# GpSimd instead of VectorE makes the second layer's rotary tables and split weights

### What does this kernel compute?

```python
def _layer(x, wqkv, qs, ksc, wo, lg, lb, w1, b1, w2, b2):
    h = shift_token(x)
    qkv = h @ wqkv
    q, k, v = jnp.split(qkv, 3, axis=-1)
    q, k, v = (to_heads(q), to_heads(k), to_heads(v))
    q = l2norm(q) * qs
    k = l2norm(k) * ksc
    q, k = rotary_xpos(q, k)
    o = local_attention(q, k, v)      # windows of 64, with the window before
    x = x + o.transpose(0, 2, 1, 3).reshape(b, n, INNER) @ wo
    ...                               # norm, gated MLP
    return x
for l in range(DEPTH):                # DEPTH = 2
    x = _layer(x, wqkv[l], q_scale[l], k_scale[l], ...)
...
x = x + 0.5 * ffn(_layernorm(x), ...)
x = x + attn(_layernorm(x), ...)
x = x + 0.5 * ffn(_layernorm(x), ...)
```

### Which lines change?

GpSimd makes what VectorE made. The four tiles of the tables come in one piece after GpSimd's part of step (0, 0, 0). The weights come in three pieces of 512 columns, one each after steps (0, 0, 1), (0, 0, 2) and (0, 0, 3). VectorE goes from step (0, 0, 3) directly to its loop. `next_tables` and `w_next` are semaphores of their own for the new writer; the number of elements computed is the same.

```diff
--- before.py
+++ after.py
@@ -254,6 +254,7 @@
         xt_ps = sem("xt_ps")
         scaled = sem("scaled")
         tables_done = sem("tables_done")
+        next_tables = sem("next_tables")
         folded = sem("folded")
         w_ps = sem("w_ps")
         w_done = sem("w_done")
@@ -263,6 +264,7 @@
         hi_done = sem("hi_done")
         h_ready = sem("h_ready")
         w_hi = sem("w_hi")
+        w_next = sem("w_next")
         w_split = sem("w_split")
         qk_done = sem("qk_done")
         qkv_done = sem("qkv_done")
@@ -1539,7 +1541,7 @@
                 k = j % 2
                 dve.wait_ge(qn_done, n + 1)
                 if isinstance(b, int) and n in (0, 16):
-                    dve.wait_ge(tables_done, L + 1)
+                    dve.wait_ge(next_tables if L else tables_done, 1)
                 if late(t, 1):
                     dve.wait_ge(qr_done, n)
                     dve.wait_ge(kr_done, n)
@@ -1651,7 +1653,7 @@
             def split_w(l):
 
                 V.tensor_copy(wqkv_s[:, l, :].bitcast(FR), wq_in[:, l, :]).then_inc(w_hi, 1)
-                dve.wait_ge(w_hi, l + 1)
+                dve.wait_ge(w_hi, 1)
                 V.tensor_tensor(wq_low[:, l, :].bitcast(FR), wq_in[:, l, :], wqkv_s[:, l, :],
                                 ALU.subtract).then_inc(w_split, 1)
 
@@ -1936,10 +1938,6 @@
                             weights()
                         if L == 0 and j == 1:
                             fold()
-                    if L == 0:
-                        tables(1)
-                        dve.wait_ge(rest_loaded, 16 * len(load_rest))
-                        split_w(1)
                     with dve.Fori(1, BATCH) as b:
                         for j in range(4):
                             step(L, b, j)
@@ -2000,7 +1998,7 @@
                 (L, b, j), n = t, num(t)
                 pool.wait_ge(qn_done, n + 1)
                 if isinstance(b, int) and n in (0, 16):
-                    pool.wait_ge(tables_done, L + 1)
+                    pool.wait_ge(next_tables if L else tables_done, 1)
                 if late(t, 1):
                     pool.wait_ge(qr_done, n)
                     pool.wait_ge(kr_done, n)
@@ -2076,13 +2074,37 @@
                 P.memset(kT, 0.0)
                 P.memset(v_s[:, 3, :], 0.0).then_inc(zeroed, 1)
 
+            def second_tables():
+
+                pool.wait_ge(first_loaded, 16 * len(load_first))
+                for j in range(TILES):
+                    cos, sin = (CS[:, o - C_KEPT + 128 * j:o - C_KEPT + 128 * j + 128]
+                                .rearrange("p (c d) -> p c d", c=2) for o in (C_COS, C_SIN))
+                    P.tensor_tensor(cosT[:, 1, j, :, :], cos, qks[:, 1, :, :], ALU.mult)
+                    for half in range(2):
+                        d, e = slice(32 * half, 32 * half + 32), slice(32 - 32 * half, 64 - 32 * half)
+                        last = P.tensor_tensor(sinT[:, 1, j, :, d], sin[:, :, d], qks[:, 1, :, e], ALU.mult)
+                last.then_inc(next_tables, 1)
+
+            def second_weights(c):
+
+                if c == 0:
+                    pool.wait_ge(rest_loaded, 16 * len(load_rest))
+                w = slice(INNER * c, INNER * c + INNER)
+                P.tensor_copy(wqkv_s[:, 1, w].bitcast(FR), wq_in[:, 1, w]).then_inc(w_next, 1)
+                pool.wait_ge(w_next, c + 1)
+                last = P.tensor_tensor(wq_low[:, 1, w].bitcast(FR), wq_in[:, 1, w], wqkv_s[:, 1, w], ALU.subtract)
+                if c == 2:
+                    last.then_inc(w_split, 1)
+
             def first_slot(j):
 
                 if j == 0:
                     pool.wait_ge(vecs_ps, 1)
                     pool.wait_ge(w_ps, 1)
                     pool.wait_ge(masks_done, 1)
-                    pool.wait_ge(tables_done, 2)
+                    pool.wait_ge(tables_done, 1)
+                    pool.wait_ge(next_tables, 1)
                     pool.wait_ge(w_split, 2)
                 pool.wait_ge(hi_done, min(18 + j, 20))
                 pool.wait_ge(qr_done, 16 + j)
@@ -2113,6 +2135,10 @@
                 for L in (2 * block_no, 2 * block_no + 1):
                     for j in range(4):
                         step(L, 0, j)
+                        if L == 0 and j == 0:
+                            second_tables()
+                        if L == 0 and j > 0:
+                            second_weights(j - 1)
                         if L == 1:
                             first_slot(j)
                     with pool.Fori(1, BATCH) as b:
```

### What did one profiled run look like?

One profiled execution on the slowest core, in us unless ns is written; L12 is line 12 of the kernel. 1 busy time (PEld: TensorE's weight loads), 2 busy tenths in 40 slices (PEclk: granted clock), 3 DMA queues, 4 the chain that ended last, 5 costly groups with the idle time before them and its releaser, 6 DMA issues. The chain is left out here.

```text
span 1049.7 us, 23561 instructions
## 1 busy us (share of the span) xinstructions
PE 943.6 (90%) x8231; PEld 642.6 (61%) x8231; DVE 795.0 (76%) x1378; ACT 689.3 (66%) x1848; POOL 488.4 (47%) x485
## 2 busy tenths in 40 slices
PE   6679999999999998998988986799999999999986
PEld 3567667676766765444544434576767667676754
DVE  4798879787887875677776754897878879787864
ACT  3467777777778774346654554677777777777854
POOL 3456556384645533133332234464646556374610
PEclk8899999999999999979998998999999999999999
DMA  7101000010001003020303000000101000010011
GB/s 224 30 22 29 20 22 20 21 32 22 22 20 30 20 20 96 7 91 3 92 3 92 3 2 11 21 23 20 30 20 30 22 21 22 21 30 20 20 31 31
DMA packets 30203, 34.46 MB, mean 33 GB/s; under 512 B 5511, under 2 KB 21175, under 8 KB 30135
## 3 DMA queue, kind: packets, MB, share of 16 engines
q1 hardware_dynamic: 28663, 33.04, 12.0%
q10 hardware_dynamic: 1152, 0.52, 0.2%
q0 software_dynamic: 320, 0.01, 0.0%
HBM read 6.10 MB, written 1.05 MB: 7 GB/s over the span
## 5 line engine op out<-in xcount | busy, mean ns | idle before, releaser
L1210 ACT ACTIVATE arena<-PS,arena 128x128 f32<-128x128 f32 x512 | 182.0, 375 | 118.4 <-DVE arena L1577 118.4
L2011 POOL TENSOR_TENSOR arena<-arena,sinT 128x512 f32<-128x512 f32 x128 | 190.4, 1509 | 116.6 <-DVE arena L1532 116.5
L2030 POOL TENSOR_TENSOR arena<-arena 128x1024 f32<-128x1024 f32 x64 | 121.9, 1905 | 91.3 <-DVE arena L1585 91.3
L644 PE MATMUL PS<-arena 128*64 128x128 f32 x1024 | 128.7, 280 | 23.4 <-ACT arena L1191 21.8
L644 PEld LDWEIGHTS PS<-arena 128*64 128x64 f32 x1024 | 113.1, 139 | 54.5 <-ACT arena L1191 46.9
L2024 POOL TENSOR_TENSOR arena<-arena 128x256 f32<-128x256 f32 x64 | 71.0, 1109 | 135.4 <-DVE arena L1546 131.4
L646 PE MATMUL PS<-arena 128*64 128x128 f32 x1024 | 128.7, 280 | 0.0
L646 PEld LDWEIGHTS PS<-arena 128*64 128x64 f32 x1024 | 113.1, 139 | 0.0
L1577 DVE TENSOR_REDUCE arena<-PS 128x4 f32<-128x512 f32 x128 | 87.9, 687 | 32.7 <-PE PS L646 31.8
L1210 ACT ACTIVATION_READ_ACCUMULATOR arena<-PS,arena 128x1 f32 x512 | 109.2, 213 | 0.0
L600 PE MATMUL PS<-wqkv_s,h_in 128*128 128x512 f32 x192 | 92.8, 483 | 13.0 <-DVE h_in L1514 12.0
(11 more groups left out here) (203 smaller groups left out, 2141.3 us busy)
## 6 DMA issues: line engine op xcount, KB each, us to landing
arena<-arena SPq DMA_DIRECT2D x128, 128.0 KB, 2.3
arena<-nsq SPq DMA_DIRECT2D x72, 128.0 KB
arena<-in_L_ffn_wqkv_dram SPq DMA_DIRECT2D x2, 768.0 KB, 7.6
arena<-constants_dram SPq DMA_DIRECT2D x1, 768.0 KB, 7.6
arena<-arena SPq DMA_DIRECT2D x48, 4.0 KB, 1.8
out_dram<-arena SPq DMA_DIRECT2D x3, 256.0 KB, 2.3
w_s<-in_L_ffn_w_dram SPq DMA_DIRECT2D x1, 682.0 KB, 7.9
arena<-in_L_attn_x_dram ACTq DMA_DIRECT2D x8, 64.0 KB, 3.6
```

The lines of the kernel that those rows point to most:

```text
L644: mm(o[0:64].rearrange("p (a c) -> p a c", a=2), qz[:, h, 0:64], split, start=False, stop=h % 4 == 3)
L1210: last = A(p_s[:, k, h, :], sc_ps[:, h * 128:(h + 1) * 128], ACT.Exp, bias=nmax[:, k, h:h + 1], accum_out=den[:, k, h:h + 1])
L2011: last = P.tensor_tensor(rs[:, 512 * c:512 * c + 512].rearrange("p (h a d) -> p h a d", h=HEADS, a=2), swapped, sinT[:, L % 2, j, c, :].re ...
L2030: P.tensor_tensor(p_s[:, k, :, :], p_s[:, k, :, :], rden[:, k, :].rearrange("p (h o) -> p h o", o=1).broadcast_to((128, HEADS, 128)), ALU. ...
```

### How fast was the old version?

| | before |
|---|---|
| median of 3 runs | 1051.83 us (1051.56 to 1053.73) |
| the profiled execution | 1052.23 us, span 1049.7 us |
| TensorE (PE) busy | 943.6 us, 90% of the span |
| VectorE (DVE) busy | 795.0 us, 76% |
| ScalarE (ACT) busy | 689.3 us, 66% |
| GpSimd (POOL) busy | 488.4 us, 47% |
| mean granted TensorE clock | 0.971 of full speed |

### What did the forecast say?

VectorE was taken to set the pace where the change acts; a gain of 4.56 us less about 0.4 us for collisions made about 4.2 us, so 1047.6 us was forecast, with a range of 1045.6 to 1050.2 us.

### Did it help?

The edit saved 0.87% of the run time.

The changed kernel took 1041.15 us (median of 4 runs, 1039.39 to 1043.39) against 1051.69 us (4 runs, 1050.54 to 1053.73): ratio 0.9913, 95% interval 0.9888 to 0.9938. In a second session the medians were 1040.76 us (6 runs) and 1051.3 us (29 runs): ratio 0.990, interval 0.987 to 0.993.

The account below looks back on a forecast made before the run.

Parts of the forecast that it names:

- the size of the term: Between the batches: without VectorE's piece, TensorE's product starts at about 62.1 us, held by its own transposes, 4.56 us earlier.
- would gain about as much: Between the batches: ScalarE, idle 7.22 us before its exponentials, gains about as much as TensorE's 4.56 us.
- the shift: After the batch change: engines run in lockstep from step to step, so the 4.56 us shift lasts to the end.
- The price at the start: At about 15 to 20 us: GpSimd's table operations run beside VectorE's split of first-layer weights, costing 0.3 to 0.6 us.
- GpSimd's high parts would slip to 60.7 us: Before the next two tiles: high parts slip from 57.91 to about 60.7 us, still before TensorE is free at 62.1 us.

### Why was the prediction wrong?

The prediction was a faster kernel, by 4.2 us, at 1047.6 us with a range of 1045.6 to 1050.2 us. The kernel took 1041.15 us against 1051.69 us: the direction was right, the size too small by more than half.

**The main cause: VectorE's piece between the batches held the whole pipeline, because VectorE paced it.** The piece (the second layer's tables and split weights) kept VectorE from 59.62 to 66.33 us. Without it the distance between VectorE's sums of squares of two neighbouring steps there, the marks, fell from 15.40 to 9.35 us, by 6.05 us. That is the largest part of the gain of about 10 us and the only large one that every trace repeats (15.40 and 15.40 us with the piece, 9.35 and 9.15 us without). In the kernel before, VectorE was idle for only 0.67 of these 15.40 us. With its 6.71 us of work gone, the distance shrank by that length, less about 0.6 us: 0.55 us in which VectorE now waited for GpSimd's rounded high parts, and small overlaps. With only the tables put back between the batches, a piece of 4.3 us, it was 12.78 us and the kernel took 1044.61 us.

**The step that failed is the size of the term.** The prediction named VectorE as the engine that sets the pace, but then took the gain to be TensorE's idle time, 4.56 us, ended by TensorE's own transposes, and said that ScalarE "would gain about as much". TensorE's product did come 4.81 us earlier, counted from the mark, near the forecast; but TensorE did not pace this place. ScalarE's exponentials waited 7.22 us for the row maxima that stood behind the piece on VectorE, and this wait fell to 1.19 us: 6.03 us, which is the gain at this place. With the changed kernel started 5 us late, with only the tables put back, and with VectorE doing the work elsewhere, the wait fell by 6.15, 2.44 and 6.15 us and the distance by 6.24, 2.62 and 6.34 us. Both idle times stood in the timeline of the kernel before, and the wrong one was taken for the gain. That TensorE had room is shown directly: with 30 spare products on TensorE its first real product came 1.9 us later, counted from the mark, and the distance between the marks grew by only 0.27 us, from 15.40 to 15.67 us. This step accounts for 1.5 us of the miss. The larger part, 4 to 5 us, comes from the rest of the run, which the prediction put at nothing when it expected the shift alone to last to the end (see the last part of this section).

**That the shift would last was right.** From 72 to 400 us the changed kernel kept a lead of 5.0 us over the kernel before, to 0.03 us.

**The price at the start was right.** Forecast were 0.3 to 0.6 us, measured 0.44 us (0.31 us in a second trace): TensorE's wait before its first product grew from 3.31 to 3.75 us, VectorE's cast from 0.96 to 1.28 us, and a pair of GpSimd's table operations from 0.59 to 2.82 us. The Trainium skill, "SBUF — State Buffer", section "SBUF: two separate sides", says that a GpSimd operation and a VectorE one in a two-port mode or with two SBUF inputs take a shared pair of ports one instruction at a time, and that the other engine blocks fully. The rows are in line with it: a cast of 0.96 us took 1.98 us beside GpSimd's products when VectorE kept the work and did the split behind step (0, 0, 1). The forecast that GpSimd's high parts would slip to 60.7 us also held (60.83 us), but its price was put at nothing because TensorE would not be free before 62.1 us. VectorE waited 0.55 us for them, and as VectorE set the pace, that came off the gain.

**The half clock behind the idle time was cheap; at other places it was not.** TensorE was granted half clock (1.2 instead of 2.4 GHz) from 66.7 to 70.1 us, right after its idle 4.5 us, and its product took 0.77 us there. Keeping TensorE busy with 17 spare products nearly up to the real one gave full clock, but moved the next mark by only 0.17 us (15.40 to 15.23 us), and the kernel took 1049.33 us, ratio 0.9995 (0.997 to 1.0019). The Trainium skill, "TensorE: Matmul & The Clock Gate", section "Terms", puts the penalty of such a stretch at its length times the missing share of the clock. By that figure the estimate is 1.7 us for 3.4 us. At this place the measurement decides: 0.17 us, as VectorE and not TensorE was waited for. At two other places the nine traces of this case (both kernels and the variants of them) come nearer to that estimate. From VectorE's last sum of squares to the end they took 53.42 to 53.66 us in the five with a half-clock stretch of 3.4 us that ended at least 6 us before the end, and 51.77 to 51.86 us in the four without one. The step from the mark of (0, 0, 2) to that of (0, 0, 3) took 10.08 to 10.24 us in the five with 3.4 us at half clock in it, and 8.81 to 8.82 us in the four with none. So one such stretch went with 1.3 to 1.9 us there. During the one at 1015.6 us TensorE was busy for all 3.40 us and VectorE for 0.69 us.

**The engine that took the work did not matter, the place did.** With VectorE doing all of it, but the tables at about 15 us and the weights behind step (0, 0, 1), the distance between the marks was 9.06 us, as short as with GpSimd. That kernel took 1046.69 us. Its split now collided with GpSimd, so that its step took 13.02 us instead of 11.42 us, and its mean granted clock was 0.9706 against 0.9736 for the changed kernel; a part of the difference is not explained.

**What the prediction had no term for, and what stays open.** The shift between the batches less the price at the start makes 5.6 us; the other 4 to 5 us of the measured gain are not from there. The first pair of traces shows 3.0 us after 400 us, the second 1.8 us, where the program did not change. They fall into three parts. First, 0.8 to 1.3 us between 400 and 704 us. That this belongs to the change is not shown: a trace of the kernel before with 17 spare products on TensorE was 3.0 us faster there than the plain one. The half-clock stretch at the start of the attention lasted 13.7 us in all four traces with the full piece and 10.2 us in all five others, but that faster trace is one of the four. Second, 0.6 us in layer 3: in the first step of its second batch VectorE stood for 0.50 us between two instructions that follow each other in its list, where the changed kernel has 0.13 us. In the next two batches the gap is 0.24 us against 0.13 us.

```profile
872.17 1.22 DVE L1520 TENSOR_REDUCE sums<-arena 128x16 f32<-128x1024 f32 x1 [0.38 <-ACT arena L1162]
873.89 0.19 DVE L1524 TENSOR_REDUCE arena<-sums 128x16 f32<-128x32 f32 x1 [0.50 <-DVE sums L1520]
```

```profile
866.35 1.22 DVE L1522 TENSOR_REDUCE sums<-arena 128x16 f32<-128x1024 f32 x1 [0.37 <-ACT arena L1164]
867.70 0.18 DVE L1526 TENSOR_REDUCE arena<-sums 128x16 f32<-128x32 f32 x1
```

The first pair is the kernel before, the second the changed one, both from VectorE's timeline at the first step of the second batch of layer 3. The gap goes with VectorE's list of instructions, not with GpSimd: it is 0.50 us in the five traces whose VectorE program has all of the work (this includes the one with it in other places), and 0.13 us in the other four. What VectorE waits for the profile does not say. Third, 1.65 us in the last steps of the first pair of traces, with a half-clock stretch at 1015.6 us in the one and none there in the other; this part comes and goes from run to run, before and after (in the second pair both traces have such a stretch and end alike, 53.60 and 53.57 us after the last mark).

The mean granted clock of all runs was 0.968 before (56 runs) and 0.9736 after (10 runs), about 67 and 55 us at half clock. Over the 56 runs of the kernel before, a run with 0.001 more clock took 0.56 us less (correlation -0.64); over the 132 runs of all kernels here, each taken about its own kernel's mean, it was 0.68 us. By these slopes the 0.0056 of clock goes with 3.1 to 3.8 us, or with 2.2 to 2.7 us if the cheap stretch behind the removed idle time (0.0016 of it) is left out. This is an estimate, as no run changed the later clock alone. With the 6.05 us between the batches, less 0.44 us at the start, and the 0.6 us of layer 3 it makes 8.4 to 10.0 us, and the means of all runs (1051.2 and 1041.5 us) differ by 9.7 us. So the later gain goes in large part with the granted clock.

Why the changed kernel is granted more of it is left open. That its later work comes earlier can be at most a part: delayed by 5.1 us at its start, the changed kernel took 1046.61 us, still 4.2 us under the kernel before, though its work up to 400 us stood where that kernel's stood. Its mean granted clock then was 0.9709, between the two.

### What carries over to other kernels?

When a one-off piece of work on one engine is to move, first look whether that engine itself has idle time in the round where the piece stands. Here VectorE had almost none (0.67 of 15.40 us), so the round shortened by the length of the piece less the new waits (6.71 us less about 0.6 us). The idle time of the busiest engine over the whole run (here TensorE, 90%) was the smaller number, 4.56 us, and the wrong one. The price of a half-clock stretch depends on the place: 3.4 us of it cost 0.17 us where VectorE was waited for and went with 1.3 to 1.9 us at two other places, so test it before counting it. Look also at what runs beside the moved work: here a clash of GpSimd and VectorE added 1.0 us to a cast of 0.96 us, and 2.2 us to a pair of GpSimd operations of 0.59 us.

### What did the runs show that was not expected?

- 30 float32 products of the identity with itself, 128 columns each and all written to one place, took 6.86 us (0.229 us each), where 8 transposes of the same shape to different places took 1.09 us (0.136 us each).
- The lockstep of the pipeline repeats to hundredths of a microsecond: three later steps of the first batches took 8.98, 9.05 and 12.85 us in the trace before and in the trace after.
- Removing or shortening a wait at 60 us came with a shorter half-clock stretch at about 456 us (10.2 instead of 13.7 us) in every trace, also where the whole program was 5 us late. It is not shown that this saved time.
- A half-clock stretch of 3.4 us cost 0.17 us behind the removed idle time, and went with 1.6 to 1.9 us in the last steps.
- With fewer instructions in VectorE's list, a gap between two of its instructions 800 us later was 0.13 us instead of 0.50 us.
